# Buckets of 128 edges instead of 256, the groups of equal cells moved to the first batches of the sort, and a longer ring of z

## What was changed

`KS`, the number of columns, goes from 440 to 416, because buckets are filled up to multiples of 128 and not 256. Each column now has a tile of its own: TensorE and VectorE load 416 tile numbers and not 220, eight to a pass of eight columns, in 52 passes and not 55; the message stage makes one addition for each column, into `en` and `en_odd` in turn, and adds the two at the end. The ring of z has eight pairs, and the squares lie in a ring of four of their own. The 17 groups of equal cells that are made during the sort come after batches 0, 1, 2, 3, 5, 7, 9, 12, 16, ... and not after every third. The first weight follows 77 counts and not 49, so that 42 weights and not 70 come before the gathers; the interleaving after the gathers is seven weights to seven counts throughout, and none after the last counts. `MID_W` stays 210.

```diff
-KS = 440
+KS = 416
-SORT_G = EARLY + -(-NBAT // 3)
+SORT_AT = {i: EARLY + n for n, i in enumerate((0, 1, 2, 3, 5, 7, 9, 12, 16, 20, 24, 28, 32, 36, 40, 44, 47))}
+SORT_G = EARLY + len(SORT_AT)
-ZS = 6
+ZS, SQ = 8, 4
-W_FROM, W_PER, W_MID = 42, 7, (7, 7, 4, 3, 7, 7)
+W_FROM, W_PER, W_MID = 70, 7, (7,) * 24 + (0,)
...
-        zz = [view(F0 + 8 * H + k * 4 * H, 4 * H) for k in range(ZS)]
+        Z_AT = F0 + 8 * H
+        zz = [view(Z_AT + k * 2 * H, 2 * H) for k in range(ZS)]
+        zsq = [view(Z_AT + (ZS + k) * 2 * H, 2 * H) for k in range(SQ)]
...
+        def z_both(q):
+            return view(Z_AT + q % ZS * 2 * H, 2, (ZS + q % SQ - q % ZS) * 2 * H)[:, :, 0:2 * H]
...
-                if i % 3 == 0:
-                    group_totals(EARLY + i // 3)
+                if i in SORT_AT:
+                    group_totals(SORT_AT[i])
...
-                    tiles[q:q + 4] = [pe.value_load(tile_ix[0:1, k:k + 1], min_val=0, max_val=NT - 1) for k in range(q, q + 4)]
+                    tiles[2 * q:2 * q + 8] = [pe.value_load(tile_ix[0:1, k:k + 1], min_val=0, max_val=NT - 1) for k in range(2 * q, 2 * q + 8)]
...
-                                      part[:, bass.ds(tiles[q], 1), :], start=part is q_high, stop=part is q_lo)
+                                      part[:, bass.ds(tiles[k], 1), :], start=part is q_high, stop=part is q_lo)
...
-                        m = pe.matmul(ps[4 + q % 4][:, 0:H], hot_d[i % 2][:, k % 8, :], zin[i % 3][:, k % 8, :],
-                                      start=(k % 2 == 0), stop=(k % 2 == 1))
+                        m = pe.matmul(ps[4 + q % 4][:, k % 2 * H:(k % 2 + 1) * H], hot_d[i % 2][:, k % 8, :], zin[i % 3][:, k % 8, :],
+                                      start=True, stop=True)
...
-            do(v.tensor_scalar(base_i[:, :], bank[:, 32:32 + NT], float(2 * P - 1), None, ALU.add))
-            do(v.tensor_scalar(base_i[:, :], base_i[:, :], 8, None, ALU.arith_shift_right))
+            do(v.tensor_scalar(base_i[:, :], bank[:, 32:32 + NT], float(P - 1), None, ALU.add))
+            do(v.tensor_scalar(base_i[:, :], base_i[:, :], 7, None, ALU.arith_shift_right))
...
-                if i % 3 == 0:
-                    equal_group(EARLY + i // 3)
+                if i == 0 or i - 1 in SORT_AT:
+                    group_cells(SORT_AT.get(i - 1, EARLY - 1))
+                if i in SORT_AT:
+                    equal_group(SORT_AT[i])
...
-                v.tensor_tensor(zacc, zacc, zz[q % ZS], ALU.add).then_inc(z_acc, 1)
+                v.tensor_tensor(zacc2, zacc2, z_both(q), ALU.add).then_inc(z_acc, 1)
...
-                for q in range(4 * i, 4 * i + 4):
+                for k in range(8 * i, 8 * i + 8):
+                    q = k // 2
                     v.wait_ge(m_sum, q + 1)
-                    wait(v, en_added, q)
-                    at_t = en[:, bass.ds(tiles[q % 4], 1), :]
-                    v.tensor_tensor(at_t, at_t, ps[4 + q % 4][:, 0:H].unsqueeze(1), ALU.add).then_inc(en_added, 1)
-            v.wait_ge(en_added, KQ)
+                    wait(v, en_added, k - 1)
+                    at_t = (en, en_odd)[k % 2][:, bass.ds(tiles[k % 8], 1), :]
+                    v.tensor_tensor(at_t, at_t, ps[4 + q % 4][:, k % 2 * H:(k % 2 + 1) * H].unsqueeze(1), ALU.add).then_inc(en_added, 1)
+            v.wait_ge(en_added, KS)
+            do(v.tensor_tensor(en, en, en_odd, ALU.add))
```

More of the change, by code:

```diff
@@ L53 @@
 PAT = 17152
-assert GRP * NG == NCH and NBAT * 8 == NCH and NPASS * 8 == KS and (NCH * P + NT * (2 * P - 1)) // (2 * P) <= KQ
+assert GRP * NG == NCH and NBAT * 8 == NCH and NPASS * 8 == KS and (NCH * P + NT * (P - 1)) // P <= KS
 BN_EPS = 1e-5
@@ L276, in gnn_kernel @@
         q_low = rounded("q_low", RD, W_)
-        en = view(RD, NT, H)
+        en, en_odd = view(RD, NT, H), view(RB, NT, H)
         F0 = RE
@@ L293, in gnn_kernel @@
         gp = view(F0, 8, H)
-        zz = [view(F0 + 8 * H + k * 4 * H, 4 * H) for k in range(ZS)]
+        Z_AT = F0 + 8 * H
+        zz = [view(Z_AT + k * 2 * H, 2 * H) for k in range(ZS)]
+        zsq = [view(Z_AT + (ZS + k) * 2 * H, 2 * H) for k in range(SQ)]
+        assert (ZS + SQ) * 2 * H <= 24 * H
+        def z_both(q):
+            return view(Z_AT + q % ZS * 2 * H, 2, (ZS + q % SQ - q % ZS) * 2 * H)[:, :, 0:2 * H]
         zsum = view(F0, 4 * H)
@@ L367, in gnn_kernel @@
         absg, nb_row = sb("absg", [P, H]), sb("nb_row", [P, H])
-        tile_ix = sb("tile_ix", [P, KQ], I32)
+        tile_ix = sb("tile_ix", [P, KS], I32)
         consts = sb("consts", [P, 16])
@@ L599, in store_z @@
                     sp.dma_start(zbuf[:, 2 * q:2 * q + 2, :],
-                                 zz[q % ZS][:, 0:2 * H].rearrange("p (a c) -> p a c", c=H)).then_inc(z_stored[s % (ZS // 2)], 16)
+                                 zz[q % ZS].rearrange("p (a c) -> p a c", c=H)).then_inc(z_stored[s % (ZS // 2)], 16)
             load_low(0)
@@ L905, in _ @@
                     act.activation(h[:, P:2 * P], u, ACT.Copy, scale=pay2[:, c:c + 1]).then_inc(lanes_ready, 1)
-                if i % 3 == 0:
-                    load_cells(EARLY + i // 3 + 2)
+                if i in SORT_AT:
+                    load_cells(SORT_AT[i] + 2)
                 if i == 30:
@@ L915, in _ @@
                     act.wait_ge(z_ready, q + 1)
-                    act.activation(zz[q % ZS][:, 2 * H:4 * H], zz[q % ZS][:, 0:2 * H], ACT.Square).then_inc(sq_ready, 1)
+                    act.activation(zsq[q % SQ], zz[q % ZS], ACT.Square).then_inc(sq_ready, 1)
                     for c in (2 * q, 2 * q + 1) if i < NBAT else ():
@@ L1185, in _ @@
                     pe.wait_ge(tile_col, 1)
-                    for b in range(2):
+                    for b in range(4):
                         m = pe.matmul(ps[7][:, b * P:(b + 1) * P], t_col[:, b:b + 1].to_broadcast([P, P]), ident[:, :],
@@ L1201, in _ @@
             q_lo = q_low[:, :].rearrange("p (t c) -> p t c", c=H)
-            tiles = [None] * KQ
+            tiles = [None] * KS
             def add_q(q):
@@ L1249, in _ @@
                 for q in range(4 * i, 4 * i + 4):
-                    wait(pe, en_added, q - 3)
+                    wait(pe, en_added, 2 * (q - 3))
                     for k in (2 * q, 2 * q + 1):
-                        m = pe.matmul(ps[4 + q % 4][:, 0:H], hot_d[i % 2][:, k % 8, :], zin[i % 3][:, k % 8, :],
-                                      start=(k % 2 == 0), stop=(k % 2 == 1))
+                        m = pe.matmul(ps[4 + q % 4][:, k % 2 * H:(k % 2 + 1) * H], hot_d[i % 2][:, k % 8, :], zin[i % 3][:, k % 8, :],
+                                      start=True, stop=True)
                     m.then_inc(m_sum, 1)
@@ L1488, in _ @@
             do(v.tensor_tensor(first, chunks_to, chunks_n, ALU.subtract))
-            emptied(v.scalar_tensor_tensor(at_0, first, float(2 * P), bank[:, 0:NT], ALU.mult, ALU.add))
+            emptied(v.scalar_tensor_tensor(at_0, first, float(P), bank[:, 0:NT], ALU.mult, ALU.add))
             after(number["base", (0,)])
@@ L1554, in _ @@
                     v.tensor_tensor(q_low[:, :], q_nat.rearrange("p t c -> p (t c)"), lhs_r[RB][:, :].bitcast(F32), ALU.subtract).then_inc(q_ready, 1)
[L1555 to L1560, removed]
             v.wait_ge(sorted_n, NCH)
@@ L1570, in _ @@
             v.wait_ge(tile_row, 1)
-            v.tensor_copy(tile_ix[0:1, :], ps[7][0:1, 0:KQ]).then_inc(tile_ready, 1)
+            v.tensor_copy(tile_ix[0:1, :], ps[7][0:1, 0:KS]).then_inc(tile_ready, 1)
             v.wait_ge(low_T, 1)
@@ L1590, in add_z @@
                 k = 2 * q % 8
-                v.tensor_tensor(zz[q % ZS][:, 0:2 * H], ps[4 + q % 2],
+                v.tensor_tensor(zz[q % ZS], ps[4 + q % 2],
                                 gp[:, k:k + 2, :].rearrange("p a c -> p (a c)"), ALU.add).then_inc(z_ready, 1)
+            zacc2 = zacc.rearrange("p (a b) -> p a b", a=2)
             def sum_z(q):
@@ L1597, in sum_z @@
                 if q == 0:
-                    v.tensor_copy(zacc, zz[0]).then_inc(z_acc, 1)
+                    v.tensor_copy(zacc2, z_both(0)).then_inc(z_acc, 1)
                     return
                 v.wait_ge(z_acc, q)
-                v.tensor_tensor(zacc, zacc, zz[q % ZS], ALU.add).then_inc(z_acc, 1)
+                v.tensor_tensor(zacc2, zacc2, z_both(q), ALU.add).then_inc(z_acc, 1)
             destination_T(0)
@@ L1621, in _ @@
             v.memset(en, 0.0)
+            v.memset(en_odd, 0.0)
             for q in range(KQ - 4, KQ):
@@ L1672, in _ @@
                     messages(i + 1)
-                tiles = [v.value_load(tile_ix[0:1, q:q + 1], min_val=0, max_val=NT - 1) for q in range(4 * i, 4 * i + 4)]
-                for q in range(4 * i, 4 * i + 4):
+                tiles = [v.value_load(tile_ix[0:1, k:k + 1], min_val=0, max_val=NT - 1) for k in range(8 * i, 8 * i + 8)]
+                for k in range(8 * i, 8 * i + 8):
+                    q = k // 2
                     v.wait_ge(m_sum, q + 1)
-                    wait(v, en_added, q)
```

(5 more changed lines are left out.)

## The program it belongs to

```python
messages = jnp.concatenate([node_rep[src], edge_rep[dst]], axis=-1)
messages = _bn_relu(messages @ W1, g1, b1)              # mean and variance over all 50,000 edges
edge_new = jax.ops.segment_sum(messages, dst, num_segments=edge_rep.shape[0])
aggregate = jax.ops.segment_sum(edge_new[dst], src, num_segments=node_rep.shape[0])
h = (1.0 + epsilon) * node_rep + aggregate
...                                                     # layer 2: norm = dinv[row] * edge_weight * dinv[col]
msg = h[row] * norm[:, None]
return jax.ops.segment_sum(msg, col, num_segments=num_nodes)
```

## The kernel as it stood

| what | us |
|---|---|
| median of three runs | 3567.82 |
| the profiled execution's own time; its span | 3576.22; 3574.5 |
| busy in the span: TensorE, VectorE, GpSimd | 2454.6, 2361.5, 1758.5 |
| first count issued by GpSimd; first weight | 141.92; 287.43 |
| first gather of the z stage | 541.62 |
| one count or weight: start to start within a group | 1.85 |
| idle of GpSimd ahead of a group of counts that follows counts | 6.2 to 7.9 |
| idle of GpSimd ahead of a group of counts that follows seven weights | 0.30 |

### One profiled run, no edit

The page is one execution under the profiler, slowest core; times in us unless marked ns, Lnnn a source line. Parts: engine busy times, 40 slices in busy tenths (PEclk is TensorE's granted clock), DMA queues, the critical chain, the costliest instruction groups (busy, mean ns, idle before and its releaser), DMA issues. The chain is left out here.

```text
span 3574.5 us, 39858 instructions
## 1 busy us (share of the span) xinstructions
PE 2454.6 (69%) x12431; PEld 1981.6 (55%) x12431; DVE 2361.5 (66%) x4528; ACT 1362.8 (38%) x2812; POOL 1758.5 (49%) x1293
## 2 busy tenths in 40 slices
PE   4668734555555552777410999879999999925998
PEld 3522213554445442666310897469988988923788
DVE  4979945777777777888970544444565566616788
ACT  2268833444444441000000434424433434423776
POOL 0357887777777677888888777730000000042000
PEclk9779865555555555888655999899999999966999
DMA  9993235665666567676432874246645545340355
GB/s 372 358 346 29 27 26 140 176 172 170 170 173 170 165 174 157 177 189 189 85 32 9 202 180 89 1 107 183 180 126 168 178 135 170 116 102 8 108 172 177
DMA packets 342209, 527.96 MB, mean 148 GB/s; under 512 B 146073, under 2 KB 227794, under 8 KB 334962
## 3 DMA queue, kind: packets, MB, share of 16 engines
q1 hardware_dynamic: 192868, 443.50, 38.6%
q0 software_dynamic: 135920, 61.56, 14.9%
q10 hardware_dynamic: 13214, 20.35, 1.7%
HBM read 376.73 MB, written 148.53 MB: 147 GB/s over the span
## 5 line engine op out<-in xcount | busy, mean ns | idle before, releaser
L1125 PE MATMUL banks<-rows_r,lhs_r 128*128 128x448 f32 x3500 | 899.0, 371 | 167.1 <-issue 123.9
L1125 PEld LDWEIGHTS banks<-rows_r,lhs_r 128*128 128x128 f32 x3500 | 665.4, 190 | 238.7 <-issue 156.9
L720 POOL DMA_INDIRECT counts<-wts x391 | 630.0, 1611 | 301.4 <-DMA counts<-ring 138.8
L733 POOL DMA_INDIRECT weights<-wts x391 | 627.3, 1604 | 159.8 <-issue 157.9
L741 POOL DMA_INDIRECT reg<-tab_p,w x440 | 431.8, 981 | 207.9 <-issue 133.1
L1125 PE MATMUL banks<-ring_r,lhs_r 128*128 128x448 f32 x1750 | 525.5, 370 | 0.0
L540 DVE SCALAR_TENSOR_TENSOR ring_r<-ring,dinv,rows_r 128x896 fp32r<-128x896 f32 (+1 forms) x300 | 303.7, 1033 | 309.9 <-ACT rows_r L527 309.6
L1213 PE MATMUL banks<-lhs_r,oT 128*128 x440 | 214.2, 487 | 395.7 <-DVE reg L1591 206.0
L527 ACT ACTIVATE rows_r<-ring,dinv 128x896 fp32r<-128x896 f32 (+1 forms) x300 | 285.1, 951 | 400.1 <-PE banks L1125 355.8
L791 POOL DMA_INDIRECT el<-tab_l,base_i x25 | 24.1, 963 | 797.9 <-DMA tab_l<-reg 790.6
L1213 PEld LDWEIGHTS banks<-lhs_r,oT 128*128 128x128 f32 x440 | 137.5, 313 | 427.9 <-issue 427.9
(11 more groups left out here) (267 smaller groups left out, 3914.3 us busy)
## 6 DMA issues: line engine op xcount, KB each, us to landing
ring<-weights SPq DMA_DIRECT2D x225, 448.0 KB
ring<-counts SPq DMA_DIRECT2D x150, 448.0 KB
zbuf<-reg SPq DMA_DIRECT2D x220, 256.0 KB
reg<-zbuf SPq DMA_DIRECT2D x55, 1024.0 KB
counts<-ring SPq DMA_DIRECT2D x25, 1568.0 KB, 16.5
weights<-ring SPq DMA_DIRECT2D x25, 1568.0 KB
ring<-weights SPq DMA_DIRECT2D x75, 224.0 KB
dr<-low_rows_d SPq DMA_DIRECT2D x55, 256.0 KB
```

What stands on the lines that cost most here:

```text
L720: pool.indirect_dma_start(counts, bass.IndirectOffsetOnAxis(ap=ix_c[:, k:k + 1], axis=0), vals_c[:, k:k + 1], None, compute_op=ALU.add).th ...
L733: pool.indirect_dma_start(weights, bass.IndirectOffsetOnAxis(ap=ix_w[:, k:k + 1], axis=0), vals_w[:, k:k + 1], None, compute_op=ALU.add).t ...
L1125: m = pe.matmul(bank[:, 0:BLK], lhs[part], rows[:, c:c + BLK], start=first, stop=last)
```

## A guess before measuring

GpSimd's queue bounds the kernel: -52, +27, -47 and +76 less 8 start pass 0 about 4 us earlier; +63 less 8 more ends weights some 17 earlier. TensorE limits the gain to about 12; forecast 3553 us, range 3505 to 3577.

## Measured

New time over old: 1.0022, so close to no change.

The changed kernel took 3579.28 us (median of 42 runs) against 3570.02 us for the kernel before in as many runs: a ratio of 1.0022, with a 95% interval of 1.0014 to 1.0030. By the ratio it is some 8 us slower (the medians differ by 9), and its median lies above the 3577 us that the forecast's range allowed. One more set of runs on another chip gave 1.0017 (1.0003 to 1.0031).

The account below looks back on a forecast made before the run.

Parts of the forecast that it names:

- What bounds the kernel: From its first count at 141.92 us until dense pass 1, GpSimd bounds the kernel, so what counts is its queue.
- moves by the 4 us only: TensorE's own work ahead of pass 1, ending just before 2360 us, moves 4 us earlier; about 12 us are gained.
- The first gather 25 us earlier: Before the gathers: 28 weights fewer give -52 us, four more groups of counts waiting 6.8 us each +27; first gather near 517 us.
- the sort would still be over in time: Sort, over by about 490 us: groups crowded into its first batches may stretch it by some 15 us, which still fits.
- 24 gathers fewer give 47 us in the z stage: z stage: 359 gathers took 700 us, 1.95 us each with the counts between them; 24 fewer give -47 us.
- the way to a slower kernel: TensorE's doubled tile loads, a third reaching the loop in 52 passes, cost 50 us: kernel 3605 us; slower overall 0.17.
- What is put off comes back, 68 us ahead of the last count: Behind the gathers, 41 more counts and weights until the last count: +76 us less some 8; pass 0 only about 4 us earlier.
- the 8 us that were to be saved at the groups of three and four weights: Between gathers and last count: short waits at these groups, some 8 us, taken off the +76 us.
- The doubled additions of the message stage are off the path: Message stage on VectorE: the doubled additions, some 65 us, fall into the empty stretch before 1960 us.

## Looking back

### Why the prediction was wrong

The forecast was 3553 us, faster by 15, in a range up to 3577; the kernel took 3579.28 us and became slower by 8. The main cause is that TensorE's doubled loads of tile numbers slow the z stage: with four loads to a pass put back alone, the kernel ran at 0.9972 of the kernel before and not at 1.0022, some 18 us less (the two ratios are from different chips). For this, and for a tail of counts and weights that cost 82 us where 68 were reckoned, the last count comes 15 us later (1972.3 us and not 1957.3; 17 us in a second pair of traces), with it dense pass 0 and all that TensorE does up to pass 1, where only 10 us of slack had been: pass 1 starts 5.8 us later (7.8 in the second pair), while the last weight, which had set that start, is issued within 1 us of where it was.

**What bounds the kernel.** Right: GpSimd's queue sets when counts and weights are complete. It was also said that TensorE's own work ahead of pass 1 ends near 2360 us, just ahead of the last weight, and this was the path that took over: its idle time ahead of pass 1 fell from 15.1 to 5.1 us. By an estimate from the 14 us that lie between the last weight and pass 1 in the kernel before, the last weight alone would have let pass 1 start near 2376 us; it started at 2381.3. The step "moves by the 4 us only" failed: TensorE's work moved by 15.7 us, and what slack it had was not worked out. The sum itself gave 12 us, not the 15 of the forecast.

**The first gather 25 us earlier.** It came 39 us earlier. The sum took 6.8 us for each wait between groups of counts; those added waited only 2.1 to 2.3 us (1.8 to 3.7 in the second trace). The longer waits belong to the first 277 us, most of them beside the clearing of the matrices by DMA at 340 to 390 GB/s; that the clearing makes them longer is argued from this alone. That the sort would still be over in time was right.

**24 gathers fewer give 47 us in the z stage.** This step failed by its size: the stage became 28 us shorter. Twelve pairs less at 3.87 us are 46 us, but the 208 that are left take 3.96 us each, 18 us in all. TensorE loads eight tile numbers ahead of each pass and not four, and stands still for some 6 us there instead of some 3; VectorE then waits for TensorE (76 us between 600 and 1300 us, where it had been 14), and GpSimd for VectorE. With four loads put back alone the z stage took 789 us, against 813 and 814 in two kernels with eight loads on the same chip, the last count came at 1940 us, pass 1 at 2351.5 us, and the kernel ran at 0.9972 of the kernel before (0.9959 to 0.9985). The kernel before, with its loads made twice and nothing else changed, took 22 us more (a ratio of 1.0063, 1.0042 to 1.0084). The prediction had this as the way to a slower kernel, at 50 us, and left it out of the sum. Doubled, the issue time did grow as it says, but less than the third that it let reach the loop arrived there: 52 passes with some 3.1 us more each are some 160 us, of which 18 to 25 reached the loop, and that was enough. The Trainium skill has the price on the page DMA: Bandwidth & Descriptors, section Latency and other measured facts: a floor of about 600 ns for a `tensor_load`. The traces, which don't list the loads themselves, fit it: the idle time ahead of a pass has a median of 6.2 us with eight loads and of 3.0 with four, some 0.77 us for each.

**What is put off comes back, 68 us ahead of the last count.** It was 82. The 41 counts and weights cost 77 us at 1.88 us, and the 8 us that were to be saved at the groups of three and four weights were not there: between its last gather and its last count GpSimd had waited but once for more than the usual 0.3 us in the kernel before, for 3.7 us. The rest is one weight that took 7.6 us in place of 1.55 at 1768 us, beside an addition that the change brings in (below). So the last count moved by -39 - 28 + 82 = +15 us, where -4 had been forecast, and the last weight by +1 and not by -17. Seven of the 41, 13 us, stand ahead of the last count and not behind it only because of the new interleaving: the kernel before issued 203 weights ahead of its last count, not 210, and 188 behind it. With the old order of groups, counts and weights put back and the buckets kept, the last count came at 1941 us, the last weight at 2347 us and pass 1 started at 2362 us; the changed kernel wasn't traced on that chip, where an estimate from the kernel with four loads and the 25 us that these save in the z stage puts its pass 1 at 2376. So the new order costs some 14 us at pass 1 by that estimate. The time with the old order was 1.0005 of the kernel before (0.9990 to 1.0019), so that the smaller buckets gain anything over it isn't shown. With only 28 weights moved from ahead of the last count to behind it, TensorE was ready 63 us ahead of pass 1, which then started at 2374.3 us behind the last weight, near the estimate of 2376; this kernel took 1.0053 of the kernel before (1.0037 to 1.0069). So freeing TensorE alone gained next to nothing, since the last weight stood close behind it.

**The doubled additions of the message stage are off the path.** Right for the 416 additions: VectorE is through at 1893 us and not at 1859, in front of an idle stretch up to the last count. With the waits ahead of them they took 94 us more (227 us and not 133), where some 65 had been reckoned. It was overlooked that the single addition of `en_odd` into `en` behind them is not off the path. It holds VectorE for 6.8 us, and the weight or count that GpSimd issues beside it took 6.6 to 7.7 us in all five traces of kernels that have this addition. That is 5 to 6 us on GpSimd's queue; no run leaves it out.

One thing is open. On the chip of these runs the three kernels built on the changed one were 13 to 20 us slower against the kernel before than the start of pass 1 says, and no trace of the kernel before was taken there. For the measured pair it isn't needed: with both kernels on one chip the ratio was 1.0017, and pass 1 started 7.8 us later.

### What to carry to other kernels

When two chains meet, and the work that is moved stands ahead of one and behind the other, work out the new end of both, and the slack between them before a gain on one is counted: here 10 us. Work that is moved out of a stage comes back at full price later unless the queue had been idle where it goes (here 77 us for 41 instructions); the queue that is busy throughout gains only by work that is no longer done. A number loaded into a register for a dynamic address is an instruction with a price of its own: halving the size of a bucket doubles the loads, and in this loop, in which three engines hand on to each other, they took back 18 to 25 of the 46 us that the saved columns are worth.

### What the runs showed of the hardware

- Loads of tile numbers by TensorE took about 0.77 us each (median of the idle times ahead of a pass that nothing but issue ends: 6.2 us with eight, 3.0 with four). Doubled in the kernel before, and nothing else changed, they brought its issue time between 600 and 1300 us from 124.9 to 289.0 us; in the changed kernel it was 295.5.
- A group of seven accumulating indirect DMAs was waited for 6.2 to 9.2 us, the last time up to 12.5, in the first 280 us, most of them with the clearing beside it at 340 to 390 GB/s, and 1.8 to 3.7 us once that was over.
- Beside a VectorE addition or subtraction of two operands in SBUF of 128 x 6400 fp32 (6.8 us) GpSimd's indirect DMA took 6.6 to 7.9 us and not 1.55, and ended 1.4 to 1.5 us after VectorE's instruction. This was so in all eight traces near 400 us, and in the five with the addition of `en_odd`. Beside a zeroing of the same size on VectorE (5.4 us, at 1344 and 1351 us in the changed kernel) it stayed at 1.55 us. The reason isn't shown.
- The stretch of gathers between passes 3 and 4 took from 217.6 to 238.4 us in the eight traces taken, with the same instructions in it. In the kernel before VectorE stood still within it for up to 6.6 us between two instructions of five elements to a partition. What ends these pauses no run here isolates.
